# Feed-forward tail rows on two halves of TensorE's rows with one shared transpose, and x scaled earlier on VectorE

**Trace summary.** One profiled execution on the slowest core, in us unless ns is written; L12 is line 12 of the kernel. 1 busy time (PEld: TensorE's weight loads), 2 busy tenths in 40 slices (PEclk: granted clock), 3 DMA queues, 4 the chain that ended last, 5 costly groups with the idle time before them and its releaser, 6 DMA issues. The chain is left out here.

```text
span 3246.6 us, 31734 instructions
## 1 busy us (share of the span) xinstructions
PE 2717.0 (84%) x10349; PEld 1394.6 (43%) x10349; DVE 2650.3 (82%) x2498; ACT 1705.8 (53%) x2427; POOL 2175.2 (67%) x1219
## 2 busy tenths in 40 slices
PE   2999999776878878978978978878867659999998
PEld 1565556452324424424414424424422125655555
DVE  6777777407999999999999999999999946777775
ACT  3444444335665756666666666666654513444443
POOL 4566666306787877877777787777787735555652
PEclk9999999987888978979978978978966669999999
DMA  3011111108678687686776776767767720110100
GB/s 103 20 49 40 49 49 39 43 13 195 155 174 198 158 194 179 163 199 167 175 189 172 179 191 165 187 167 176 189 164 187 188 75 14 33 33 26 32 26 20
DMA packets 173304, 387.82 MB, mean 119 GB/s; under 512 B 22502, under 2 KB 90150, under 8 KB 172902
## 3 DMA queue, kind: packets, MB, share of 16 engines
q1 hardware_dynamic: 155382, 367.06, 45.5%
q10 hardware_dynamic: 17776, 18.94, 2.0%
HBM read 308.26 MB, written 52.49 MB: 111 GB/s over the span
## 5 line engine op out<-in xcount | busy, mean ns | idle before, releaser
L971 POOL TENSOR_TENSOR mix_scan<-mix_scan,mix_bc 128x1024 f32<-128x1024 f32 x512 | 1204.6, 2355 | 396.0 <-DVE mix_scan L1126 395.3
L1126 DVE TENSOR_TENSOR_SCAN mix_scan<-mix_decay,mix_ps_du 128x1024 f32<-128x1024 f32 x512 | 1170.0, 2285 | 63.1 <-ACT mix_decay L1072 20.6
L1138 DVE TENSOR_TENSOR mix_ps_du<-mix_ps_du,mix_bc 128x1024 f32<-128x1024 f32 x512 | 618.2, 1207 | 134.6 <-PE mix_ps_du L1239 134.0
L1239 PE MATMUL mix_ps_du<-mix_stack,mix_sel 96*128 96x512 bf16 x1024 | 366.6, 446 | 376.5 <-DVE mix_scan L1126 355.0
L716 PE MATMUL ffn_ps_gate_up<-ffn_w_gate_up,ffn_xT 128*128 128x512 f32 (+1 forms) x1536 | 656.5, 564 | 14.3 <-DVE ffn_h L480 14.0
L1072 ACT ACTIVATE mix_decay<-mix_decay,mix_a_neg 128x1024 f32<-128x1024 f32 x512 | 573.7, 1141 | 114.2 <-DMA mix_decay<-delta_rows 113.2
L755 PE MATMUL ffn_ps_down<-ffn_w_down,ffn_hT 128*128 128x256 f32 (+1 forms) x1536 | 382.4, 391 | 12.1 <-ACT ffn_hT L639 12.1
L716 PEld LDWEIGHTS ffn_ps_gate_up<-ffn_w_gate_up,ffn_xT 128*128 128x128 f32 x1536 | 273.1, 191 | 259.6 <-issue 218.3
L1239 PEld LDWEIGHTS mix_ps_du<-mix_stack,mix_sel 96*128 96x128 bf16 x1024 | 78.6, 103 | 685.6 <-DVE mix_scan L1126 554.9
L612 POOL TENSOR_TENSOR ffn_h_scaled<-ffn_h,ffn_h_recip 128x1408 f32<-128x1408 f32 x64 | 188.3, 2943 | 235.4 <-ACT ffn_h_recip L689 235.4
L1221 PE MATMUL mix_ps_y<-mix_scan,mix_red 128*32 128x512 f32 x2048 | 340.3, 747 | 4.8 <-POOL mix_scan L971 4.8
(11 more groups left out here) (136 smaller groups left out, 3712.8 us busy)
## 6 DMA issues: line engine op xcount, KB each, us to landing
mix_decay<-delta_rows SPq DMA_DIRECT2D x512, 512.0 KB, 7.1
mix_stack<-mix_parts SPq DMA_DIRECT2D x384, 64.0 KB, 2.0
delta_rows<-mix_delta SPq DMA_DIRECT2D x32, 512.0 KB, 3.1
ffn_x<-_attn_hidden_states_dram SPq DMA_DIRECT2D x32, 256.0 KB, 3.1
after_ffn<-ffn_y SPq DMA_DIRECT2D x32, 256.0 KB, 3.2
normed_ffn<-ffn_y_normed SPq DMA_DIRECT2D x32, 256.0 KB, 3.2
mix_x_tokens<-normed_ffn SPq DMA_DIRECT2D x32, 256.0 KB, 12.1
mix_x_residual<-after_ffn ACTq DMA_DIRECT2D x32, 256.0 KB, 4.0
```

What stands on the lines that cost most here:

```text
L971: G.tensor_tensor(wt, wt, bc[:, r % 2, 1, :], ALU.mult).then_inc(hc_done, 1)
L1126: V.tensor_tensor_scan(w[:, slot % RING, :], da[:, slot % SPREADS, :], ps_du[:, slot % 2, :], 0.0, ALU.mult, ALU.add).then_inc(scan_done, 1)
L1138: V.tensor_tensor(ps_du[:, slot % 2, :], ps_du[:, slot % 2, :], bc[:, r % 2, 0, :], ALU.mult)\
L1239: ins = M(ps_du[:, slot % 2, h * 512:(h + 1) * 512], const.sel[0:SEL, i, :], stack[:, c % 2, q, h * 512:(h + 1) * 512], start=True, stop=True)
```

**Old kernel.**

| | before |
|---|---|
| median of three runs | 3248.03 us |
| lowest, highest | 3246.77, 3251.04 us |
| profiled execution, its own time | 3248.44 us |
| profiled span | 3246.6 us |
| TensorE busy | 2717.0 us (84%) |
| VectorE busy | 2650.3 us (82%) |
| GpSimd busy | 2175.2 us (67%) |
| ScalarE busy | 1705.8 us (53%) |
| matmul instructions | 10349 |

**Computes.**

```python
def fp4_quant_dequant(x):                       # blocks of 16 along the last dim
    scale = jnp.maximum(max(abs(xb)) / 6.0, 1e-12)
    idx = jnp.searchsorted(_MID, jnp.abs(xb / scale))
    return _GRID[idx] * jnp.sign(xb) * scale

def fp4_linear(x, w):
    return einsum('bsk,nk->bsn', fp4_quant_dequant(x), fp4_quant_dequant(w))

def ffn(x):                                     # 256 -> 704 -> 256, float32
    h = silu(fp4_linear(x, w_gate)) * fp4_linear(x, w_up)
    return fp4_linear(h, w_down)

x = x + 0.5 * ffn(layernorm(x))                 # x is 8 x 1024 x 256
x = x + mixer(layernorm(x))                     # selective scan, not touched by the change
x = x + 0.5 * ffn(layernorm(x))
```

**Modification.** The last 64 columns of h of both tiles are laid side by side in hq, so that one transpose puts tile 0's into rows 0 to 63 and tile 1's into rows 64 to 127. The last 64 rows of the down weights are kept twice, in both halves of the partitions. Each tile has a PSUM tile of its own for the down product; tile 0's last product is made with tile 1's, each on its own half of the rows. The transposed x of tile 0 has a PSUM tile of its own, and its wait for the result is gone. GpSimd writes hq in two instructions instead of one, and ScalarE copies the transposed h in one instead of two. VectorE scales x ahead of the results, and both results stand together behind it. The weights are stored and loaded whole; the counts of their waits go from 48 to 32. In the weights' stage ScalarE makes two copies more. Left out of the diff are the DMA lines and the order of their waits.

```diff
@@ -299,7 +299,12 @@
                         nc.scalar.activation(const.conv_diag[:, c, t, :], ident[:, :], ACT.Copy,
                                              scale=const.cw[:, c, t:t + 1])
             act.wait_ge(turned, n + 1)
-            nc.scalar.activation(dst, pst[0:cols, n % 2, 0:rows], ACT.Copy).then_inc(kept, 1)
+            ins = nc.scalar.activation(dst, pst[0:cols, n % 2, 0:rows], ACT.Copy)
+            if cols == LASTK:
+                lastcol = (n - len(turns) + ND * KD) // KD * P
+                ins = nc.scalar.activation(wd[LASTK:2 * LASTK, KD - 1, lastcol:lastcol + P],
+                                           pst[0:cols, n % 2, 0:rows], ACT.Copy)
+            ins.then_inc(kept, 1)
 
         act.wait_ge(alog_turned, 1)
         nc.scalar.activation(const.aneg[:, :], pst[:, len(turns) % 2, 0:DI // NCH], ACT.Exp).then_inc(alog_exp, 1)
@@ -419,9 +423,11 @@
     LATE = 0 if dst_normed is None else 2
     psG = a.ps("gate_up", [P, 1536])
     psT = ps_turned[:, :, :].rearrange("p a b -> p (a b)")
-    psDX = a.ps("down", [P, 2, D])
-    psH, psD = psT[:, 0:KH * P], psDX[:, 0, :]
-    psX = [psDX[:, 1, :], psT[:, KH * P:KH * P + D]]
+    psD = [a.ps(f"down{t}", [P, D]) for t in range(2)]
+    psX0 = a.ps("x_turned", [P, D])
+    psH = psT[:, 0:KH * P]
+    psX = [psX0[:, :], psT[:, KH * P:KH * P + D]]
+    REST = (KH - 1) * P
 
     V = nc.vector
 
@@ -525,8 +530,6 @@
                     dve.wait_ge(sig.x_turned, i * 2)
                 V.tensor_tensor(blocks(xq[:, (j + 1) % 2, :]), blocks(xt[:, :]), spread(xs[:, (j + 1) % 2, :]),
                                 ALU.mult).then_inc(sig.xq_done, 1)
-            if Y:
-                result(0, j, i)
             if L:
                 dve.wait_ge(sig.hk_done, i)
                 V.scalar_tensor_tensor(hn[:, l2, :], hk[:, :], KNEE, hn[:, l2, :], ALU.add, ALU.add)\
@@ -554,23 +557,24 @@
                  .then_inc(sig.hs_done, 1)
                 dve.wait_ge(sig.hs_done, i + 1)
                 V.reciprocal(hr[:, :], hs[:, j % 4, :]).then_inc(sig.hrc_done, 1)
+            if X2:
+                dve.wait_ge(sig.xr_done, i + 3)
+                if on(j, i, 1):
+                    dve.wait_ge(sig.xq_done, i + 2)
+                V.tensor_tensor(blocks(xt[:, :]), blocks(xn[:, s2, :]), spread(xr[:, :]), ALU.mult)\
+                 .then_inc(sig.xt_done, 1)
             A = dst_normed is not None and on(j, i, -3)
             if A:
                 dve.wait_ge(sig.y_stats_done, i - 2)
                 if on(j, i, -4):
                     dve.wait_ge(sig.y_shift_done, i - 3)
             if Y:
+                result(0, j, i)
                 result(1, j, i)
             if A:
                 for t in range(2):
                     ins = V.bn_aggr(ymv[:, t, :], ystats[:, t, :])
                 ins.then_inc(sig.y_mv_done, 1)
-            if X2:
-                dve.wait_ge(sig.xr_done, i + 3)
-                if on(j, i, 1):
-                    dve.wait_ge(sig.xq_done, i + 2)
-                V.tensor_tensor(blocks(xt[:, :]), blocks(xn[:, s2, :]), spread(xr[:, :]), ALU.mult)\
-                 .then_inc(sig.xt_done, 1)
             if Y and dst_normed is not None:
                 dve.wait_ge(sig.y_done, i * 2 - 2)
                 if on(j, i, -3):
@@ -603,8 +607,14 @@
                 pool.wait_ge(sig.hround_done, i)
                 if on(j, i, -3):
                     pool.wait_ge(sig.h_turned, i * 2 - 4)
-                G.tensor_tensor(blocks(hq[:, l2, :]), blocks(hn[:, l2, :]), spread(hs[:, (j - 1) % 4, :]),
-                                ALU.mult).then_inc(sig.hq_done, 1)
+                of = hn[:, l2, :].rearrange("p (t n b) -> p t n b", t=2, b=QBLOCK)
+                by = hs[:, (j - 1) % 4, :].rearrange("p (t n) -> p t n", t=2).unsqueeze(3)\
+                    .to_broadcast([P, 2, NH, QBLOCK])
+                for lo, hi in ((0, REST // QBLOCK), (REST // QBLOCK, NH)):
+                    to = hq[:, l2, 2 * lo * QBLOCK:2 * hi * QBLOCK]
+                    ins = G.tensor_tensor(to.rearrange("p (t n b) -> p t n b", t=2, b=QBLOCK), of[:, :, lo:hi, :],
+                                          by[:, :, lo:hi, :], ALU.mult)
+                ins.then_inc(sig.hq_done, 1)
             if on(j, i, 0):
                 pool.wait_ge(sig.hr_done, i + 1)
                 if on(j, i, -2):
@@ -635,9 +645,8 @@
             act.wait_ge(sig.h_turned, i * 2 + (t - 3))
             if on(j, i, -3):
                 act.wait_ge(sig.down_done, i * 2 + (t - 5))
-            A.activation(hT[:, t, 0:(KH - 1) * P], psH[:, 0:(KH - 1) * P], ACT.Copy)
-            A.activation(hT[0:LASTK, t, (KH - 1) * P:KH * P],
-                         psH[0:LASTK, (KH - 1) * P:KH * P], ACT.Copy).then_inc(sig.hT_kept, 1)
+            hi = REST + t * P
+            A.activation(hT[:, t, 0:hi], psH[:, 0:hi], ACT.Copy).then_inc(sig.hT_kept, 1)
 
         def keep_x(t, j, i):
             act.wait_ge(sig.x_turned, i * 2 + (t + 3))
@@ -725,17 +734,16 @@
                 pe.wait_ge(sig.hT_kept, i * 2 + (t - 4))
             if t == 0 and on(j, i, 0):
                 pe.wait_ge(sig.xT_kept, i * 2 + 2)
-            for k in range(KH):
-                c = min(P, F - k * P)
-                ins = nc.tensor.transpose(psH[0:c, k * P:(k + 1) * P],
-                                          hq[:, j % 2, t * F + k * P:t * F + k * P + c], ident[:, :])
+            for k in range(KH - 1):
+                ins = nc.tensor.transpose(psH[:, k * P:(k + 1) * P],
+                                          hq[:, j % 2, t * REST + k * P:t * REST + (k + 1) * P], ident[:, :])
+            if t == 1:
+                ins = nc.tensor.transpose(psH[:, REST:], hq[:, j % 2, 2 * REST:], ident[:, :])
             ins.then_inc(sig.h_turned, 1)
 
         def turn_x(t, j, i):
             if t == 0:
                 pe.wait_ge(sig.xq_done, i + 2)
-                if on(j, i, -2):
-                    pe.wait_ge(sig.y_done, i * 2 - 3)
             elif on(j, i, -2):
                 pe.wait_ge(sig.hT_kept, i * 2 - 2)
             for k in range(KX):
@@ -746,15 +754,16 @@
 
         def down(t, j, i):
             pe.wait_ge(sig.hT_kept, i * 2 + (t - 3))
-            if on(j, i, -3) or (t == 1 and on(j, i, -2)):
-                pe.wait_ge(sig.y_done, i * 2 + (t - 4))
-            if t == 1 and on(j, i, 1):
-                pe.wait_ge(sig.xT_kept, i * 2 + 3)
-            for k in range(KH):
-                c = min(P, F - k * P)
-                ins = M(psD, hT[0:c, t, k * P:(k + 1) * P], wd[0:c, k, :],
-                        start=(k == 0), stop=(k == KH - 1))
-            ins.then_inc(sig.down_done, 1)
+            if on(j, i, -3):
+                pe.wait_ge(sig.y_done, i * 2 + (t - 5))
+            for k in range(KH - 1):
+                M(psD[t][:, :], hT[:, t, k * P:(k + 1) * P], wd[:, k, :], start=(k == 0), stop=False)
+            if t == 1:
+
+                for half in range(2):
+                    rows = slice(half * LASTK, (half + 1) * LASTK)
+                    M(psD[half][:, :], hT[rows, 1, REST:], wd[rows, KH - 1, :], start=False, stop=True)\
+                     .then_inc(sig.down_done, 1)
 
         def step(j, i):
             for t in range(2):
```

More of the change, by code:

```diff
@@ L310, in _ @@
         act.dma_start(wgu_out, wgu[:, :, :]).then_inc(stored, 16)
-        act.dma_start(wd_out[:, 0:KD - 1, :], wd[:, 0:KD - 1, :]).then_inc(stored, 16)
-        act.dma_start(wd_out[0:LASTK, KD - 1, :], wd[0:LASTK, KD - 1, :]).then_inc(stored, 16)
+        act.dma_start(wd_out, wd[:, :, :]).then_inc(stored, 16)
     return alog_exp, 1
@@ L458, in _ @@
             sp.dma_start(wgu[:, :, :], wgu_in).then_inc(sig.w_loaded, 16)
-            sp.dma_start(wd[:, 0:KH - 1, :], wd_in[:, 0:KH - 1, :]).then_inc(sig.w_loaded, 16)
-            sp.dma_start(wd[0:LASTK, KH - 1, :], wd_in[0:LASTK, KH - 1, :]).then_inc(sig.w_loaded, 16)
+            sp.dma_start(wd[:, :, :], wd_in).then_inc(sig.w_loaded, 16)
         span(sp, step, -4, T + 2 + LATE * 3 // 2, 8, base)
@@ L467, in _ @@
         if stored is not None:
-            sp.wait_ge(stored, 48)
+            sp.wait_ge(stored, 32)
     @block.vector
@@ L488, in result @@
                     dve.wait_ge(sig.yn_done, i - 5)
-            V.scalar_tensor_tensor(y[:, (j - 2) % 4, t, :], psD, 0.5, x[:, (j - 2) % 8, t, :],
+            V.scalar_tensor_tensor(y[:, (j - 2) % 4, t, :], psD[t][:, :], 0.5, x[:, (j - 2) % 8, t, :],
                                    ALU.mult, ALU.add).then_inc(sig.y_done, 1)
@@ L706, in gate_up @@
                 if j == 0 and t == 0 and wgu_in is not None:
-                    pe.wait_ge(sig.w_loaded, 48)
+                    pe.wait_ge(sig.w_loaded, 32)
                 if j == 0 and t == 0 and prepared is not None:
```

**After the run.** Change in run time: -1.7%.

| | before | after |
|---|---|---|
| median | 3247.41 us (4 runs) | 3192.89 us (4 runs) |
| lowest, highest | 3246.77, 3251.04 | 3187.42, 3198.32 |
| profiled span | 3246.6 us | 3187.5 us |
| ratio of times | | 0.983, 95% interval 0.9808 to 0.9851 |

The kernel became 54.5 us faster, 1.7%. The profiled spans, one execution each, differ by 59.1 us. The forecast was 3205 us.

A forecast was written before the change was run, and what follows sets the result against it. TensorE was taken to bound both feed-forward stages. 0.63 us (half passes) and 0.11 us (transpose) made 0.74 us a step, 47 us over 64 steps; less some microseconds for new waits, this gave 3205 us, range 3190 to 3232 us.

The forecast's parts named there:

- What bounds the kernel: Both feed-forward stages: TensorE, busy 399.15 of 400 and 447.51 of 450 us; a step shortens by what its stream loses.
- The main cause: Down products: four half passes and the switching round them cost about 1.66 us a step; now they stand together once.
- the overlap: Half-row down products of both tiles: three pass times instead of four, 0.63 us a step saved.
- the full 0.83 us: Half-row down products: the saving a step if the two row halves ran wholly at the same time.
- The transpose: TensorE's transposes of h: one of six goes, 0.11 us a step saved.
- The new waits: First tile: 0.75 us less nearly uses up h's 1.0 us lead, so some microseconds are taken off the gain.
- The count of steps: Feed-forward stages: 64 steps of two tiles, each 0.74 us shorter, 47 us in all.
- The other moves lie beside the path: The other moves on VectorE, GpSimd and ScalarE were claimed to lie beside the path; no size given.

**Why the prediction was right, and where its sizes were off.**

**What bounds the kernel: right.** The prediction read that TensorE is the limit in both feed-forward parts and that a step gets shorter by what leaves its stream. After the change TensorE is busy 397.80 of 400 us in a window of the first part and 350.00 of 350 us in one of the second. A step of two tiles went from 17.20 to 16.19 us, counted from the start of tile 0's down products to the next. The profiled span fell by 59.1 us, the median by 54.5 us, from 3247.41 to 3192.89 us (0.983, interval 0.9808 to 0.9851).

**The main cause: the half-row products of the two tiles now stand together, at work at the same time.** The four half passes with both tiles' halves take 0.63 us, as long as the two of one tile took before. So tile 0's pair costs nothing in its new place, and in its old place 0.72 us went, with 0.11 us more from the gate and up products that no longer follow a half-row product: 0.83 of the 1.01 us. With both halves put on the same rows, and all else kept, the stretch took 1.06 us, the step 16.62 us and the kernel 3215.09 us: the overlap alone is 0.43 us of a step and 22 us of the kernel. The other 0.40 us is what the start times show for having one half-row stretch a step instead of two; no run took it apart from the rest. Together with the saved transpose and 0.07 us in tile 1's down products it is the 32 us that were left in that run.

**The step that was mis-sized: the overlap, from a row read at the wrong clock.** The prediction expected three pass times for four half passes, 0.63 us saved a step (0.62 by its own terms, 0.83 less one pass of 0.215). Its reason was that in the mixer eight passes of 512 columns on four column groups take 1.94 us, where it put the serial time at 3.4 us. But 3.4 us is eight passes of 0.43 us at the full clock, and that row lies in a stretch with a granted clock of 0.50, the 1.2 GHz level. Here are that stretch of the kernel before, one at the full clock, and the same eight passes in the latter (each window's line ends with the granted clock, the DMA share and GB/s):

```profile
1501.00:1503.00 2.00, 2.00 (x9) 0.20 (x8) 1.91 (x2) 1.24 (x2) 1.62 (x1) 0.50 1.05 238
1519.00:1521.00 2.00, 2.00 (x14) 0.59 (x13) 1.91 (x2) 0.60 (x1) 1.46 (x1) 1.00 0.82 248
```

```profile
1519.87 1.06 PE L1221 MATMUL mix_ps_y<-mix_scan,mix_red 128*32 128x512 f32 x8
```

At the full clock the eight take 1.06 us and not 1.94. The second four start 0.45 us behind the first four there and 0.85 us behind them at the half clock, about one pass time each. So passes on four column groups overlap wholly, as those on two row halves do, and read with its clock the mixer's row spoke for the full 0.83 us, a figure that the prediction gave and did not choose. The Trainium skill ("TensorEngine Tiling (Array Packing)", Key Properties) states that different tiles can execute weight loads and matmuls in parallel; by that rule two half-row products cost the time of one, and the trace agrees, 0.63 us against 1.06 us on the same rows. The same section says that a change of tiling mode drains TensorE. The rows agree in kind: a half-row stretch stands behind a gap of 0.33 us between weight loads, and the products behind a half-row one took 0.11 us longer.

That 0.83 us was also measured is partly luck. The prediction took a tile's down products as 2.98 us, from the start of their weight load; from product to product they are 2.88 and 2.96 us, which leaves 1.54 us a step for the half passes and what surrounds them, not 1.66. And it left out the 0.11 us in the products behind. The two slips nearly cancel.

**The transpose: right.** 0.11 us was forecast, 0.10 us measured.

**The new waits: one came, of 1.6 us.** The prediction took 5 us off its 47 us because tile 0's shorter down product would nearly use up the 1.0 us that h had in hand. It does: h is ready at 2877.76 us and the next product starts at 2878.04, so 0.28 us are left. But that was enough in all steady steps but one, in the first part:

```profile
335.13 3.67 PE L725 MATMUL ffn_ps_gate_up<-ffn_w_gate_up,ffn_xT 128*128 128x512 f32 x8 [1.62 <-DVE ffn_h L485]
```

**The count of steps: too high.** The prediction multiplied by 64 steps. At the measured 1.01 us that would be 65 us, but the first product of the first part and the first transpose of the mixer lie 582.7 us apart before and 553.2 us after, and from the first product of the second part to the end it is 569.9 us before and 541.9 us after: 29.5 and 27.9 us, 57.4 us together. The first steps of a part gained almost nothing, since TensorE waits for VectorE's h there: from its first such wait to its fourth it is 20.91 us in both kernels (77.70 to 98.61, 77.13 to 98.04).

So the forecast of 42 us missed 17 us by the size of the step (0.74 against 1.01 us) and most of the 5 us for waits, and had 7 us too many by the count. That it came within 12 us of the measured 3192.89 us is in part because these errors offset each other. About 0.05 us of the step has no shown cause; two copies of tile 1's h instead of one cost only 0.02 us.

**"The other moves lie beside the path": right for the whole change, wrong as a reason.** The new place for the scaling of x gave nothing by itself: moved alone in the kernel before, 3250.57 us, ratio 1.0003 (0.9994 to 1.0013). But taken back alone from the changed kernel, it cost 116 us: 3309.07 us, with a step of 18.30 us. There both results stand ahead of the scaling and make it start 0.13 us behind GpSimd's multiply of h; it then ended only when GpSimd was through, after 3.00 us instead of 0.63, and TensorE waited 1.85 us a step at the end of the chain. With x scaled between the two results it started 0.19 us ahead of GpSimd and the kernel took 3188.02 us (3187.17 to 3188.79); with GpSimd held back by one wait, in the slow order, 3186.48 us (3183.77 to 3189.88). Both ranges overlap with that of the change (3187.42 to 3198.32). So moving tile 0's result to the end pays only if the scaling of x is moved ahead, or GpSimd is held; the prediction did not see it, since VectorE had about a quarter of its time free. The kernel before had won this race by 0.19 us in the second part and by only 0.04 us in the first.

The Trainium skill ("SBUF — State Buffer", Who interferes with whom) states that a VectorE instruction with two SBUF inputs contends with a GpSimd instruction that reads SBUF, and that the issue order decides which of them blocks. The traces agree in both directions: with GpSimd first VectorE took 3.00 us instead of 0.63, with VectorE first by 0.19 us GpSimd took 2.93 us instead of 2.60. The results, whose one input is in PSUM, ran beside GpSimd at 0.74 us for two.

**What to carry to other kernels.**

Where a contraction leaves a remainder of at most half the rows, give the remainders of two tiles one half each, next to each other, with accumulators of their own: here the second one was free, and one half-row stretch fewer in the stream came on top. Before a duration of TensorE is carried from one stretch to another, read the granted clock of both. When an instruction is moved on VectorE, look in the trace at what GpSimd does at its new time, even if VectorE has time to spare: between the order with one result ahead of the scaling and the order with both, 0.3 us of delay cost 2.1 us a step by losing one race. A wait that fixes who goes first was worth as much as the right order.

**What the runs showed of the hardware.**

- Four float32 passes of 64 rows took 0.63 us on two row halves and 1.06 us on one; their weight loads were 0.30 us busy against 0.73 us.
- Eight float32 passes of 512 columns, two on each of four column groups, took 1.06 us at a granted clock of 1.00 and 1.94 us at 0.50; in both, the second four started about one pass time behind the first four.
- VectorE's multiply of 128x512 with both inputs in SBUF took 3.00 us when it began 0.13 us behind a GpSimd multiply of 2.59 us and 2.85 us when it began 0.29 us behind. It took 0.63 us when it began 0.47 us ahead of one, and 0.68 us both when it began 0.19 us ahead and when GpSimd was held until it was over. GpSimd's multiply took 2.60, 2.93 and 3.07 us with VectorE's ahead of it by 0.47, 0.19 and 0.04 us.
- In a kernel that TensorE bounds, with VectorE 82% busy in a window of the changed kernel, one VectorE instruction of 0.63 us that began 0.6 us later, and so behind GpSimd's, lengthened the whole by 3.6% (3309.07 against 3192.89 us).
